# Next chunk's convolution moved one pair forward, its tokens formed behind the norms, and its low-rank product and first drive put ahead of the dense part, in a chunked delta-rule attention with a routed feed-forward

## What was changed

DVE runs the convolution behind the masks of the second pair and not the third; behind the third pair it runs the norms, then the product that makes `h`, then the scaled rows. The product of `au` moves behind the dense part's `zu`. ACT runs the tanh of the tokens ahead of the copy of the last turned `kend`. PE runs the low-rank product and the first drive ahead of its wait for the banks `bd` and of the dense part's `u1`; the other three drives stay behind `u1`. No arithmetic is added or removed. Cut to its core:

```diff
@@ ACT
             act.activation(tz[:, :], cacc.rearrange("p b t -> p (b t)"), ACT.Tanh).then_inc(tz_ready.sem, 1)
+        def low_rank(f):
             b = bank_of["au"]
             act.wait_ge(b.drained.sem, b.emptied(f, "au"))
             act.activation(tau, zau[:, :], ACT.Tanh).then_inc(tau_ready.sem, 1)
...
+            if nxt:
+                tokens(nxt)
             ends_turned(c, HP - 1)
             if nxt:
-                tokens(nxt)
+                low_rank(nxt)
@@ PE
-        def tokens(f):
-            b = bank_of["au"]
-            pe.wait_ge(h_ready.sem, h_ready.at(f, 1))
-            pe.wait_ge(b.drained.sem, b.freed(f, "au"))
-            settle(f)
-            pe.matmul(b.t[0:R, :], wau[:, :], h[:, :], start=True, stop=True).then_inc(b.full.sem, 1)
-            for p in range(HP):
+        def tokens(f, part):
+            if part == 0:
+                b = bank_of["au"]
+                pe.wait_ge(h_ready.sem, h_ready.at(f, 1))
+                pe.wait_ge(b.drained.sem, b.freed(f, "au"))
+                settle(f)
+                pe.matmul(b.t[0:R, :], wau[:, :], h[:, :], start=True, stop=True).then_inc(b.full.sem, 1)
+            for p in ((0,), range(1, HP))[part]:
                 b = bank_of[f"sd{p}"]
...
             values(c, 0)
+            if nxt:
+                pe.wait_ge(bn.drained.sem, bn.emptied(c, "ss"))
+                tokens(nxt, 0)
             for j in range(2):
                 pe.wait_ge(bd[j].drained.sem, bd[j].freed(c, "d0"))
             if last:
                 head_on_tensor(pe, last, room, "u1", lambda: settle(c))
             if nxt:
-                pe.wait_ge(bn.drained.sem, bn.emptied(c, "ss"))
-                tokens(nxt)
+                tokens(nxt, 1)
             predict(c, 0, runs)
@@ DVE: silus(f) is split into silu_tokens (makes h), low_rank (makes zau), silu_low_rank (makes au)
                 head_on_vector(dve, last, room, "zu")
+            if nxt:
+                silu_low_rank(nxt)
+            if last:
                 head_on_vector(dve, last, room, "u1")
...
                 unit_rows_of(c, p)
+                if p == HP - 3 and nxt:
+                    convolve(nxt)
                 if p == HP - 2:
+                    norms(c)
                     if nxt:
-                        convolve(nxt)
-                    norms(c)
+                        silu_tokens(nxt)
                     for n in range(HP - 1):
                         scaled_rows(c, n)
                 if p == HP - 1:
                     scaled_rows(c, p)
             if nxt:
-                silus(nxt)
+                low_rank(nxt)
             solve(c, nxt, last)
```

More of the change, by code:

```diff
@@ L1037, in first @@
             tokens(c)
+            low_rank(c)
             drives(c)
@@ L1373, in first @@
             pe.wait_ge(s_zero, n_made)
-            tokens(c)
+            tokens(c, 0)
+            tokens(c, 1)
             for step in range(STEPS):
@@ L1414, in convolve, with silu_tokens @@
                                          in1=cacc, op0=ALU.mult, op1=ALU.add).then_inc(conv_step.sem, 1)
-        def silus(f):
+        def silu_tokens(f):
             dve.wait_ge(tz_ready.sem, tz_ready.at(f, 1))
@@ L1429, in silus, with silu_low_rank @@
             dve.tensor_scalar(zau[:, :], b.t[0:R, :], 0.5, bau[:, 0:1], ALU.mult, ALU.add).then_inc(b.drained.sem, 1)
+        def silu_low_rank(f):
             dve.wait_ge(tau_ready.sem, tau_ready.at(f, 1))
@@ L1783, in first @@
             dve.wait_ge(s_zero, n_made)
-            silus(c)
+            silu_tokens(c)
+            low_rank(c)
+            silu_low_rank(c)
             driven(c)
```

## The computation

```python
def attention(x, ...):                           # x: (16, 256, 128), H=8 heads, DK=64, DV=128
    h = rms(x, w_norm_in)
    h = silu(conv_b + sum(pad(h)[:, j:j + T] * conv_w[:, j] for j in range(4)))   # the "tokens"
    q, k = unit(h @ wq), unit(h @ wk);  v = h @ wv
    sd = h @ w_spike                             # the "drives"
    ab = silu(h @ w_au + b_au) @ w_ad + b_ad     # the low-rank product
    for t in range(T):                           # scan
        mem = DECAY * mem + sd[t];  spike = mem > THR;  mem = mem - spike * THR
        alpha = sigmoid(ab[t] + alpha_spike * spike);  beta = sigmoid(...)
        s = s * alpha;  s = s - beta * k (k s);  s = s + beta * k v;  out[t] = q s
    y = x + rms(out, w_hn) @ w_out * sigmoid(silu(x @ w_u1 + b_u1) @ w_u2 + b_u2)
    return y + silu(rms(y) @ w_ff1) * (rms(y) @ w_ff3) @ w_ff2
x = layernorm(x + attention(x, ...))
x = layernorm(x + routed_ffn(x, ...))            # one of 8 experts for each token
```

## Where the time went without the edit

| what | value |
|---|---|
| time, median of 3 | 1830.35 us (1830.22 to 1835.26) |
| profiled execution | 1824.58 us, span 1822.6 us |
| PE matmul busy | 1431.6 us (79%) |
| PE weight load busy | 949.7 us (52%) |
| DVE busy | 1279.6 us (70%) |
| ACT busy | 632.0 us (35%) |
| POOL busy | 352.7 us (19%) |
| mean granted TensorE clock | 0.865 of full speed |

### Profiler output for the unedited kernel

One profiled execution on the slowest core, in us unless ns is written; L12 is line 12 of the kernel. 1 busy time (PEld: TensorE's weight loads), 2 busy tenths in 40 slices (PEclk: granted clock), 3 DMA queues, 4 the chain that ended last, 5 costly groups with the idle time before them and its releaser, 6 DMA issues. The chain is left out here.

```text
span 1822.6 us, 47051 instructions
## 1 busy us (share of the span) xinstructions
PE 1431.6 (79%) x18540; PEld 949.7 (52%) x18568; DVE 1279.6 (70%) x3341; ACT 632.0 (35%) x1342; POOL 352.7 (19%) x515
## 2 busy tenths in 40 slices
PE   2677988797868887797869886897879897964775
PEld 0352764365625653375536662575436663652665
DVE  5578577966787767866886678875796768544564
ACT  4431354124421353133422352125312442222564
POOL 1210141014200330014101420024001410111232
PEclk8559997899699988898899978998789878986998
DMA  8991001000010001000100001000100000012223
GB/s 248 326 267 27 8 8 31 12 14 20 8 24 22 5 21 30 18 8 20 31 1 23 22 3 30 19 8 20 31 12 19 14 19 18 13 52 83 69 71 124
DMA packets 128139, 81.97 MB, mean 45 GB/s; under 512 B 75185, under 2 KB 118513, under 8 KB 127922
## 3 DMA queue, kind: packets, MB, share of 16 engines
q1 hardware_dynamic: 124466, 69.94, 14.0%
q0 software_dynamic: 3456, 8.95, 1.5%
HBM read 27.72 MB, written 51.15 MB: 43 GB/s over the span
## 5 line engine op out<-in xcount | busy, mean ns | idle before, releaser
L790 POOL COPY kx<-kend_t 32x256 f32<-32x256 f32 x256 | 104.6, 409 | 777.0 <-PE ps L1358 757.1
L1293 PE MATMUL ps<-wv,ident 128*128 128x512 f32 x320 | 167.6, 656 | 10.6 <-DVEq L1662 10.6
L1737 DVE SCALAR_TENSOR_TENSOR state<-state,gam,ps 128x128 f32<-128x128 f32 x512 | 137.4, 340 | 44.7 <-PE ps L1358 34.9
L1681 DVE TENSOR_TENSOR nv<-ps,nrm 128x512 f32<-128x512 f32 x64 | 44.2, 691 | 135.5 <-PE ps L1212 135.3
L1651 DVE TENSOR_TENSOR nv<-kq,kq_blk 128x31 f32<-128x31 f32 (+15 forms) x248 | 114.9, 463 | 16.7 <-ACT mem L853 10.8
L1358 PE MATMUL ps<-w,kx 128*64 128x128 f32 x2048 | 125.9, 276 | 0.0
L1358 PEld LDWEIGHTS ps<-w,kx 128*64 128x64 f32 x2048 | 110.5, 137 | 12.7 <-issue 12.7
L1529 DVE TENSOR_TENSOR kq_leaf<-kq,eleaf 128x1024 f32<-128x1024 f32 x32 | 41.6, 1301 | 105.3 <-ACT kq L883 105.2
L1293 PEld LDWEIGHTS ps<-wv,ident 128*128 128x128 f32 x320 | 65.5, 214 | 93.0 <-issue 76.4
L233 PE MATMUL ps<-eleaf,wf 128*128 128x512 f32 x112 | 63.8, 698 | 49.0 <-DVEq L1662 29.4
L1001 ACT ACTIVATE w<-ps 128x512 f32<-128x512 f32 x64 | 38.2, 597 | 170.9 <-PE ps L1314 170.9
(11 more groups left out here) (313 smaller groups left out, 3329.6 us busy)
## 6 DMA issues: line engine op xcount, KB each, us to landing
slot_d<-row SPq DMA_DIRECT2D x16, 2064.0 KB, 20.4
xin<-slot_d SPq DMA_DIRECT2D x39, 129.0 KB, 2.1
a_d<-yt SPq DMA_DIRECT2D x8, 512.0 KB, 2.6
kq_blk<-a_d SPq DMA_DIRECT2D x32, 128.0 KB, 2.8
u_d<-kq SPq DMA_DIRECT2D x8, 512.0 KB, 2.6
ub<-u_d SPq DMA_DIRECT2D x128, 32.0 KB, 1.9
wall<-in_w SPq DMA_DIRECT2D x8, 512.0 KB, 7.6
xt<-in_xT POOLq DMA_DIRECT2D x8, 256.0 KB, 3.6
```

The source lines that it names most:

```text
L790: m = pool.tensor_copy(kx[part, :, b4, :], kend_t[part, g, 2 * q:2 * q + 2, :])
L1293: pe.matmul(bw.t[:, :], ident[:, :], wv[:, 0:512], start=True, stop=True)
L1737: k = dve.scalar_tensor_tensor(out=state[:, hp, b, :], in0=state[:, hp, b, :], scalar=gam[:, hp, b:b + 1], in1=bd[j].t[:, DV * x:DV * x + ...
```

## Measured

Run time went down by 1.6%.

The kernel after took 1805.26 us (median of 4, 1800.00 to 1809.74) against 1830.68 us before in the same comparison: ratio 0.984, 95% interval 0.980 to 0.987, 25.4 us less. The profiled execution took 1800.00 us with a span of 1798.0 us. On the other chips used later, the kernel before had medians of 1826.9 to 1836.6 us, so results of different comparisons are set side by side by their ratios to the kernel before, not by their times. A time forecast in an expectation counts from about 1831 us before.

The account below looks back on a forecast made before the run. The prediction took DVE, then two side-by-side chains (matrices through memory; h to drives), to bound each chunk before the solve. 5.0 us in six looped chunks plus about 4 in the first made 34, taken as 32: 1798 us, range 1788 to 1814.

Parts of the forecast that it names:

- the second chain: Before the solve: h, low-rank product, four drives; last drive copied at 1315.36 us, later than the memory chain by about 1.5 us.
- the first, the return: From the last scaled rows through memory, the triangular matrices let the solve begin 7.56 us later, at 1313.71.
- the early h: Ahead of the scaled rows, h is made some 8 us earlier, so the drives follow and are ready at an estimated 1310.0.
- the price of the convolution in its new place: Behind the second pair, the 4.3 us convolution fills a 4.12 us DVE gap, delaying the fourth pair by about 0.2 us.
- the missing gap: Other chunks lack the 4.12 us gap; convolution delays the fourth pair, h adds 0.7 us per store: about 1836 us; slower 0.04.
- The first chunk: The first chunk, which has no dense part, was to gain about 4 us.
- 3.5 for the store: In each looped chunk, the store of the triangular matrices starts about 3.5 us earlier: 4.3 less 0.2 less 0.6.
- 1.5 for the drives: At the solve's start, the drives' chain, later by about 1.5 us, would end together with the matrices' return.

## Looking back

### Why the prediction was right, and where its terms were off

The time, 1805.26 us, lies within the range of 1788 to 1814 and 25.4 us below the kernel before; 32 were forecast, on 1798. Below, four stretches of a looped chunk are told apart: the "pairs" up to the last scaled rows, the "return" from there until DVE copies the first of the matrices that came back from memory, the "solve", and the "tiles" behind it. **The main cause of the gain is that DVE no longer waits for the next chunk's drives and for the dense part's gate at the start of the solve: in a looped chunk the solve takes 48.6 us against 51.5, which is 18 of the 25 us over six chunks.** The convolution in an idle gap of DVE gives 9 more, and a longer return of the matrices takes 5 back.

*The drives come off the path.* The prediction said that the second chain (h, low-rank product, four drives) was the later by 1.5 us and would end together with the first, the return. Measured, the solve's second row follows its first copy after 0.43 us on the mean of six chunks, and before after 1.89: a gain of 1.5 us, as forecast, and the last drive is in `mem` 2.1 us ahead of that copy. But the prediction put it down to the early h. The runs say that it needs the order too. With only the early h the solve still waited (52.0 us, ratio 1.002); with the product of `au` moved behind the dense part's `zu` as well, the solve fell to 50.3 us, ratio 0.996; with the whole change but the convolution, PE's order included, to 48.4, ratio 0.987. And with all but the early h the solve was at 51.7, ratio 0.993, where the moved convolution alone has 51.8 and 0.995. The reason is program order: ACT's copies of the drives stand behind the dense part's tanh, which waits for `zu` on DVE, which stood behind the product of `au`. With ACT's copies put ahead of that tanh, the drives were early too, but the tanh came late and the kernel took 1838.8 us, ratio 1.006.

*The gate was left out of the sum.* Behind its first step the solve waits for the dense part's gate, 11.0 us over six waits before. The change takes this wait away: 1.7 us a chunk (1.83 to 0.18), a gain that the prediction has no term for. With the whole change but the dense part first on PE, the solve waited for the gate again, 1.2 us a chunk in the trace.

*The mis-sized term: the price of the convolution in its new place.* The prediction read there an idle gap of DVE of 4.12 us, and so a delay of the fourth pair by about 0.2 us. 4.12 us was one chunk's gap, and the largest of six: 1.14, 0.00, 1.28, 0.00, 3.16 and 4.12 us. In the chunk that was read the delay was indeed nothing (12.6 us before and 12.7 after from the third pair's first row to the fourth's). On the mean of the six that step grew from 10.9 to 13.2 us, a delay of 2.3 us and not of 0.2. The end of the pairs behind it was 3.7 us shorter (18.3 to 14.6), just as forecast (4.3 less 0.6), so the store started 1.5 us earlier and not 3.5. The convolution moved alone shows the same: pairs 1.8 us shorter, ratio 0.995. The prediction named the missing gap as the strongest way to the other side; it held for about half of the convolution's 4.3 us.

*The return was taken as fixed.* From the last scaled rows to the first copy the prediction had 7.56 us before and after. It rose from 7.4 to 8.2 on the mean. As PE no longer waits for the drives, it starts the first tile's small products with the state (32 of them) about 3 us ahead of the copy, where it was 1 us behind it, and a 16 KB instruction packet follows each time. In the full change the packet fell among the loads in 10 of 12 returns of two runs, which took about a microsecond more. With the small products behind the solve's first step no packet fell there in 12 returns, and the return was 7.3 and 7.6 us on the mean of the two runs. The time of the kernel was not distinguished from that of the full change (ratios 0.981 and 0.984, intervals overlapping).

*The first chunk* was to give 4 us. From the third pair's first row to the solve's second row it took 40.6 us against 42.0, 1.4 less; in the fourth pair's masks DVE now waited 2.22 us for PE, which takes back much of what the moved convolution left free. The third pair itself started 1.3 us later in the trace after, so that the first copy came at 140.07 us against 139.76.

The sum, for each looped chunk: forecast 3.5 for the store and 1.5 for the drives, 5.0. Measured: store 1.5, return 0.85 against it, drives 1.5, gate 1.65, tiles 0.1; a later wait of the solve for the dense part's rows is 0.2 longer. Together 3.7, and 3.8 by the chunk's length. One term was twice too large and one cost was left out; one gain was left out too. That the time lies within the range is in part luck: without the gate's 1.65 us in six chunks, which the prediction did not see, it would be about 1815 us (an estimate), just above the range.

### What to carry to other kernels

Before work is moved into an idle gap, read that gap in every turn of the loop, not in one: here it was 4.12 us in the chunk that was looked at and 1.6 us on the mean. An engine that waits for a result may wait for another engine's place in its program order; moving the producer earlier gains nothing until each engine on the way runs its part in the same order. When a wait falls away, ask what now runs inside the transfer that has become the end of the chain.

### What the runs showed of the hardware

- In the returns of two runs of the full change an instruction packet of 16 KB took 0.88 to 1.2 us on the DMA queues. Where it fell among loads of 128 B rows, the last of these landed about a microsecond later (4.3 to 4.8 us from first issue to copy without, 5.3 to 5.9 with), and in the seventh chunk of the full change their last 1.3 us ran at 5 to 14 GB/s in place of about 180. The Trainium skill ("Runtime: NRT & Kernel Launch", section "Instruction fetch mechanics") says that the stream is refilled in 16 KiB blocks and that the cost is "mostly hidden". The size agrees with this trace; hidden it is not where a small transfer is the end of the chain.
- DVE products with two inputs in SBUF took longer while POOL's differences ran beside them: 1.55 us for 0.75, and 1.20 for 0.55 for a `TENSOR_SCALAR` with one input. The Trainium skill ("SBUF — State Buffer", section "Who interferes with whom") says that a DVE instruction with two SBUF inputs contends with a GpSimd instruction that reads SBUF, and that `tensor_scalar` can contend where it runs in a 2-port mode; the first agrees with the rows, and in which mode the second ran no trace here shows. The page's words that in such a mode the loser blocks for the whole instruction were not put to a test here.
- The tile stretch had two lengths, 88.2 us at a mean granted clock of 0.98 of full speed and 91.8 at 0.95, in both kernels and across the experiments. That accounts for much of the scatter of a single kernel; what sets it was not found.
